# Row maxima transposed whole and split from PSUM; stacked low-rank weights made a step later

### Which function is being tuned?

```python
xn = _layernorm(x, axis=-1)
# attention
scores = jnp.einsum('bhtd,bhsd->bhts', q, k) * scale
probs = jax.nn.softmax(scores + causal, axis=-1)
y = jnp.einsum('bhts,bhsd->bhtd', probs, v)
# each of 8 experts, on all 4096 tokens
def expert(muW, gW, gqa, gqb, gs, uW, uqa, uqb, us, dW, dqa, dqb, ds, w):
    xe = x + w @ muW.T
    gate = jax.nn.silu(_fused_linear(xe, gW, gqa, gqb, gs, w))
    up = _fused_linear(xe, uW, uqa, uqb, us, w)
    return _fused_linear(gate * up, dW, dqa, dqb, ds, w)
# _fused_linear: x @ W.T plus a scaled mix of 8 rank-8 products
...
x = x + attention(xn) + ffn(xn)
```

### What does the change do?

Where the maxima are split, and when the stacked weights are made.

The f32 maxima (now in two buffers by turns) are transposed whole at x0b of the even step. VectorE splits them on 16 partitions of 128 from PSUM, behind its maximum of x1a, into a tile that three transfers carry to the three rows of the query stack. The rest after the first part stays in PSUM. The stacked weights' matmuls go from step 1 to step 2, their rounding on ScalarE with them, and finish_cat from the end of step 1 to step 3 behind x0b; so in step 3 the bank y_ps serves x2a alone and x1a and x1b go to max_ps. In step 5 the split of the second weight piece is done in two halves at two places instead of at one.

```diff
@@ -823,10 +821,8 @@
...
-        mx = sb("row_max", [P, HQ * BLK], F32)
-        mrest = sb("row_max_rest", [P, HQ * BLK], F32)
-        mparts = sb("row_max_parts", [P, 3, HQ * BLK], BF16)
-        m_t = sb("row_max_t", [3 * HQ * BLK, P], BF16)
+        mx = [sb(f"row_max{s}", [P, HQ * BLK], F32) for s in range(2)]
+        m_t = sb("row_max_t", [HQ * BLK, 3, P], BF16)
...
@@ -848,6 +844,9 @@
         def bank_of(t, at):
 
+            if t == 3:
+
+                return (y_ps if at == "x2a" else ma_ps), (2 if at in ("x2a", "x2b") else 1)
             if t % 2 == 1:
                 return (y_ps if at in ("x1a", "x2a") else ma_ps), (2 if at in ("x1a", "x1b", "x2a", "x2b") else 1)
             return (s_ps if at == "x2a" else ma_ps), (2 if at in ("x2a", "x2b") else 1)
@@ -862,7 +861,7 @@
...
-        m_turned_out = s_ps[0:3 * HQ * BLK, 0:P // 2].bitcast(BF16)
+        m_turned_out, m_rest = s_ps[0:HQ * BLK, 0:P], s_ps[0:HQ * BLK, P:2 * P]
@@ -949,8 +948,9 @@
                     if t % 2 == 0:
-                        sp.wait_ge(m_copied, quad + 1)
-                        sp.dma_start(q_st[q % 2][KS:KM].rearrange("j h t -> j (h t)").rearrange("j (n t) -> j n t", t=P), m_t[:]).then_inc(m_in, 16)
+                        sp.wait_ge(m_part, 4 * quad + 4)
+                        for j in range(3):
+                            sp.dma_start(q_st[q % 2][KS + j:KS + j + 1].rearrange("j h t -> j (h t)").rearrange("j (n t) -> j n t", t=P), m_t[:, j]).then_inc(m_in, 16)
...
@@ -1034,13 +1034,14 @@
-                def split_second(f, ws):
+                def split_second(f, ws, rows):
 
                     dve.wait_ge(piece_rounded, NP * f + 3)
-                    for rows, src, dst in ((GATE, 0, 1), (UP, 2, 3)):
-                        last = nc.vector.tensor_tensor(w[ws][rows, SL + dst * P:SL + (dst + 2) * P], raw[0][rows, src * P:(src + 2) * P],
-                                                       w[ws][rows, WX + src * P:WX + (src + 2) * P].bitcast(F32), ALU.subtract)
-                    last.then_inc(piece_split, 1)
+                    src, dst = (0, 1) if rows == GATE else (2, 3)
+                    v = nc.vector.tensor_tensor(w[ws][rows, SL + dst * P:SL + (dst + 2) * P], raw[0][rows, src * P:(src + 2) * P],
+                                                w[ws][rows, WX + src * P:WX + (src + 2) * P].bitcast(F32), ALU.subtract)
+                    if rows == UP:
+                        v.then_inc(piece_split, 1)
...
@@ -1049,26 +1050,26 @@
...
-                def maximum(quad, k, bank):
+                def maximum(quad, slot, k, bank):
 
                     x = k - k % 8 + BLOCK_OF[k % 8]
                     wd = (x % BLK + 1) * P
                     wait_first(dve, passed, row_scored, NBLOCK * quad + k + 1)
                     nc.vector.tensor_tensor_reduce(out=bank[:, 0:wd], in0=bank[:, 0:wd], in1=g["causal_bf"][:, TT - wd:TT],
                                                    scale=1.0, scalar=NEG, op0=ALU.add, op1=ALU.max,
-                                                   accum_out=mx[:, x:x + 1]).then_inc(maxed, 1)
+                                                   accum_out=mx[slot][:, x:x + 1]).then_inc(maxed, 1)
...
                 def split_max(quad):
 
-                    dve.wait_ge(maxed, NBLOCK * quad + NBLOCK)
-                    reached(dve, m_turned, quad)
-                    nc.vector.tensor_scalar(mparts[:, 0], mx[:], -1.0, None, ALU.mult).then_inc(m_part, 1)
+                    dve.wait_ge(m_turned, quad + 1)
+                    reached(dve, m_in, 48 * quad)
+                    nc.vector.tensor_scalar(m_t[:, 0], m_turned_out, -1.0, None, ALU.mult).then_inc(m_part, 1)
                     dve.wait_ge(m_part, 4 * quad + 1)
-                    nc.vector.scalar_tensor_tensor(mrest[:], mx[:], -1.0, mparts[:, 0], ALU.mult, ALU.subtract).then_inc(m_part, 1)
+                    nc.vector.scalar_tensor_tensor(m_rest, m_turned_out, -1.0, m_t[:, 0], ALU.mult, ALU.subtract).then_inc(m_part, 1)
                     dve.wait_ge(m_part, 4 * quad + 2)
-                    nc.vector.tensor_copy(mparts[:, 1], mrest[:]).then_inc(m_part, 1)
+                    nc.vector.tensor_copy(m_t[:, 1], m_rest).then_inc(m_part, 1)
                     dve.wait_ge(m_part, 4 * quad + 3)
-                    nc.vector.tensor_tensor(mparts[:, 2], mrest[:], mparts[:, 1], ALU.subtract).then_inc(m_part, 1)
+                    nc.vector.tensor_tensor(m_t[:, 2], m_rest, m_t[:, 1], ALU.subtract).then_inc(m_part, 1)
...
@@ -1083,19 +1084,21 @@
                     ahead = not (last and q == NQ - 1)
                     def attend(at):
                         if ahead:
-                            maximum(quad + 1, 8 * (t % 2) + ROWS_AT.index(at), bank_of(t, at)[0])
+                            maximum(quad + 1, (q + 1) % 2, 8 * (t % 2) + ROWS_AT.index(at), bank_of(t, at)[0])
                     if first:
                         weight(0, 0, 0)
                     attend("x0b")
+                    if t == 3 and not last:
+                        finish_cat(e + 1, 1 - ws)
+                    if t == 5 and not last:
+                        split_second(e + 1, 1 - ws, GATE)
                     attend("x1a")
                     if t % 2 == 0:
-                        dve.wait_ge(m_turned, quad + 1)
-                        reached(dve, m_in, 16 * quad)
-                        nc.vector.tensor_copy(m_t[:], m_turned_out).then_inc(m_copied, 1)
+                        split_max(quad)
                     attend("x1b")
+                    if t == 5 and not last:
+                        split_second(e + 1, 1 - ws, UP)
                     attend("x2a")
-                    if t == 5 and not last:
-                        split_second(e + 1, 1 - ws)
                     if t == 6 and not last:
                         scale_third(e + 1)
                     if t % 2 == 0 and not first:
...
@@ -1127,20 +1130,16 @@
                     attend("O1")
-                    if t == 1 and not last:
-                        finish_cat(e + 1, 1 - ws)
-                    if t % 2 == 1 and ahead:
-                        split_max(quad + 1)
...
@@ -1223,15 +1222,15 @@
                     attend("O0")
+                    if t == 2 and not last:
+
+                        reached(act, out_done, 2 * 8 * e)
+                        round_cat(e + 1, 1 - ws)
                     attend("LR")
                     if not (last and t == B - 1):
                         round_low(n + 1)
                     attend("O1")
                     if not last:
-                        if t == 1:
-
-                            reached(act, out_done, 2 * 8 * e)
-                            round_cat(e + 1, 1 - ws)
                         for p in ROUND_AT[t]:
                             round_piece(e + 1, 1 - ws, p)
...
@@ -1382,10 +1381,10 @@
-                def turn_max(quad):
+                def turn_max(quad, slot):
                     reached(pe, exped, NGROUP * quad)
-                    wait_first(pe, passed, m_part, 4 * quad + 4)
-                    nc.tensor.transpose(m_turned_out, mparts[:].rearrange("p j n -> p (j n)"), g["ident_bf"][:]).then_inc(m_turned, 1)
+                    wait_first(pe, passed, maxed, NBLOCK * quad + NBLOCK)
+                    nc.tensor.transpose(m_turned_out, mx[slot][:], g["ident"][:]).then_inc(m_turned, 1)
...
@@ -1430,17 +1429,19 @@
                             if at == "x2a" and t % 2 == 0:
-                                pe.wait_ge(m_copied, quad + 1)
+                                pe.wait_ge(m_part, 4 * quad + 4)
+                            if t == 3 and at == "x2a" and not last:
+                                pe.wait_ge(cat_ready, e + 2)
                             row_scores(quad + 1, (q + 1) % 2, k, *bank_of(t, at))
-                        if at == "x1a" and t % 2 == 0:
-                            turn_max(quad)
+                        if at == "x0b" and t % 2 == 0:
+                            turn_max(quad, q % 2)
                         if at in GROUP_AT[t % 2]:
                             group = GROUP_AT[t % 2][at]
                             if group == 0:
-                                pe.wait_ge(m_in, 16 * quad + 16)
+                                pe.wait_ge(m_in, 48 * quad + 48)
                             key_scores(quad, q % 2, group)
                         if at == "x1b" and t % 2 == 0 and not first:
-                            mix(quad - 1, e + 1 if t == 0 or last else e + 2)
+                            mix(quad - 1, e + 1 if t <= 2 or last else e + 2)
...
```

More of the change, by code:

```diff
@@ L262, in _ @@
                 split_weights(1)
-                dve.wait_ge(ident_in, 16)
-                nc.vector.tensor_copy(g["ident_bf"][:], g["ident"][:])
                 dve.wait_ge(const_in, 16 * len(g["consts"]) + 16)
@@ L837, in experts @@
         v_in, m_in, y_kept, passed = sem("v_in"), sem("m_in"), sem("y_kept"), sem("passed")
```

(16 more changed lines are left out.)

### What does the profiler show before the change?

How to read it: one execution, slowest core, us unless ns; L and a number is a source line. 1 busy time by engine, 2 the same in 40 slices (tenths; PEclk the granted TensorE clock), 3 DMA queues, 4 the chain that set the end, 5 groups by cost and what they waited for, 6 DMA issues and landing times. The chain is left out here.

```text
span 1513.3 us, 25349 instructions
## 1 busy us (share of the span) xinstructions
PE 1332.3 (88%) x6528; PEld 890.0 (59%) x6528; DVE 1007.5 (67%) x2360; ACT 706.4 (47%) x1186; POOL 734.5 (49%) x774
## 2 busy tenths in 40 slices
PE   6886999588999999999999999989999999999855
PEld 4664777255566656566566655555666566665533
DVE  6876778556766776677667766666777667676433
ACT  3555445244444545455454554444445455544411
POOL 1334222246555556565455556555555565555524
PEclk9998999699999999999999999999999999999977
DMA  5776222223223333232332333223332232222235
GB/s 178 214 201 191 64 64 77 78 73 92 81 72 96 104 81 86 88 98 82 88 89 80 90 101 91 80 74 90 103 88 72 90 101 86 79 83 62 70 115 200
DMA packets 106987, 149.56 MB, mean 99 GB/s; under 512 B 17441, under 2 KB 55457, under 8 KB 105697
## 3 DMA queue, kind: packets, MB, share of 16 engines
q1 hardware_dynamic: 105696, 143.80, 32.2%
q0 software_dynamic: 1152, 4.19, 0.7%
HBM read 109.40 MB, written 38.14 MB: 97 GB/s over the span
## 5 line engine op out<-in xcount | busy, mean ns | idle before, releaser
L1304 POOL TENSOR_TENSOR h<-h,scalar_rep 128x512 f32<-128x512 f32 (+1 forms) x128 | 165.1, 1290 | 469.8 <-DVE h L1116 415.7
L1199 ACT ACTIVATE prob<-score_ps 128x512 f32<-128x512 f32 x256 | 152.7, 596 | 426.9 <-PE score_ps L1397 425.3
L1057 DVE CUSTOM_DVE_ANT_0 max_ps<-max_ps,causal_bf 128x128 f32<-128x128 f32 (+3 forms) x411 | 209.7, 510 | 125.0 <-PE max_ps L1382 119.1
L84 PE MATMUL expert_gu<-x_hi,expert_w 128*128 128x512 f32 x384 | 191.0, 498 | 7.1 <-issue 7.1
L1382 PE MATMUL max_ps<-k_stack,q_stack 96*128 96x128 bf16 (+3 forms) x411 | 132.1, 321 | 65.6 <-DVE row_max L1057 62.4
L1264 POOL TENSOR_TENSOR eh_lo<-h,eh_hi 128x512 fp32r<-128x512 f32 (+1 forms) x128 | 161.2, 1280 | 15.5 <-ACT eh_hi L1155 12.5
L85 PE MATMUL expert_gu<-x_lo,expert_w 128*128 128x512 f32 x384 | 154.9, 403 | 0.0
L1382 PEld LDWEIGHTS max_ps<-k_stack,q_stack 96*128 96x128 bf16 x411 | 40.3, 98 | 193.8 <-DVE row_max L1057 122.1
L86 PE MATMUL expert_gu<-x_hi,expert_w 128*128 128x512 f32 x384 | 154.2, 402 | 0.0
L1397 PE MATMUL score_ps<-q_stack,k_stack 99*128 99x512 bf16 (+3 forms) x512 | 123.6, 302 | 4.7 <-ACT prob L1202 2.8
L84 PE MATMUL expert_out<-eh_hi,expert_w 128*128 128x512 f32 x256 | 110.6, 432 | 2.9 <-DVE eh_lo L1022 1.5
(11 more groups left out here) (193 smaller groups left out, 3200.1 us busy)
## 6 DMA issues: line engine op xcount, KB each, us to landing
soft_rep<-sw_scr SPq DMA_DIRECT2D x128, 128.0 KB
scalar_rep<-sw_scr SPq DMA_DIRECT2D x64, 256.0 KB, 3.6
qk_scr<-qk_split SPq DMA_DIRECT2D x64, 192.0 KB, 2.7
v_scr<-v_tok SPq DMA_DIRECT2D x8, 1024.0 KB, 3.9
v_stack<-v_scr SPq DMA_DIRECT2D x32, 256.0 KB, 3.2
y_scr<-low SPq DMA_DIRECT2D x32, 256.0 KB, 2.1
q_stack<-qk_scr SPq DMA_DIRECT2D x64, 96.0 KB
k_stack<-qk_scr SPq DMA_DIRECT2D x64, 96.0 KB
```

Of the source, the lines that this page charges most:

```text
L84: nc.tensor.matmul(out, w_hi, x_hi, start=start, stop=False)
L1057: nc.vector.tensor_tensor_reduce(out=bank[:, 0:wd], in0=bank[:, 0:wd], in1=g["causal_bf"][:, TT - wd:TT], scale=1.0, scalar=NEG, op0=ALU.a ...
L1199: nc.scalar.activation(o, s_ps[:], ACT.Exp, scale=SCALE).then_inc(exped, 1)
L1304: nc.gpsimd.tensor_tensor(h[c][rows], h[c][rows], srep[rows], ALU.mult).then_inc(scaled, 1)
```

### How long did it take before?

| | before |
|---|---|
| time, median of 3 | 1518.46 us (1516.44 to 1518.61) |
| time of the profiled execution | 1515.03 us |
| its span | 1513.3 us |
| TensorE busy | 1332.3 us (88%) |
| VectorE busy | 1007.5 us (67%) |
| ScalarE busy | 706.4 us (47%) |
| GpSimd busy | 734.5 us (49%) |

### Faster or slower?

The edit saved 4.7% of the run time.

| | before | after |
|---|---|---|
| time, median of 4 runs each | 1517.45 us | 1447.07 us |
| ratio after / before | | 0.9533, 95% interval 0.9511 to 0.9555 |
| span of the profiled execution | 1513.3 us | 1443.9 us |
| TensorE busy | 1332.3 us | 1313.3 us |
| span less TensorE busy | 181.0 us | 130.6 us |

The kernel became 4.7% faster, about 70 us; 1468 us was forecast, between 1454 and 1494. Of the 69.4 us between the two spans, 50.4 us are idle time of TensorE and 19.0 us are busy time, although the matmuls are the same 6528 in number.

A forecast was written before the change was run, and what follows sets the result against it. TensorE was taken to set the pace in the expert stage, idling mostly on the row maximum. From 1518 us, 62 us of waits came off and 12 us of new costs were added: 1468 us, between 1454 and 1494.

The forecast's parts named there:

- the three places: Row-maximum waits: odd step's end, 1.18 us; stacked weights finished ahead, 2.58; second piece split at once, 1.23; about 55 us.
- The prediction's sum: Whole kernel: 1518 us, less 62 us of row-maximum waits, plus 12 us of new costs, gives 1468 us.
- The new costs: Expert stage: 5 us for finishing stacked weights in step 3, 3 us for f32 transposes, 4 us for uncovered waits.
- Finishing the stacked weights in step 3: In step 3, one bank serving two more scores may hold TensorE about 0.7 us, 7 times, 5 us.
- the transposes in f32: Transposes of the row maxima on TensorE: about 0.1 us longer each in f32, 3 us in all.
- the new waits behind the faster TensorE: An allowance of 4 us for waits that the faster TensorE uncovers.
- The count behind the forecast: Row-maximum waits: some 24 quads at 1.18 us, 7 at 2.58 and 7 at 1.23, about 55 us.
- The way to be slower: First key score: negated maxima arrive later, 2.5 us in each of 32 quads, 80 us, about 1536 us; slower: chance 0.06.

### Why was the prediction too cautious?

**The main cause.** The kernel became about 70 us faster (1447.07 us where 1468 was forecast) because TensorE no longer waits for row maxima behind VectorE's split: that wait fell from 62.4 to 13.4 us, and with it went the stretches at half clock that followed the longest waits. The transposed maxima with their split at the new place do nearly all of it: with them alone the kernel was 3.9% faster, about 59 us, where all the changes, but for the rest of the split kept in SBUF, gave about 63 us beside the same kernel before.

**What was right.** The direction, and the three places: the split at the end of the odd step, the stacked weights just ahead of it, the second weight piece in one go. The prediction's sum, 62 us of waits less 12 us of new costs, forecast 50 us; TensorE's idle time fell by 50.4 us (181.0 to 130.6). That the two agree so closely is luck, as the costs below show.

**The step that failed** is the sum "1518 - 62 + 12 = 1468": it priced a gap at the gap's own length. TensorE's busy time fell too, from 1332.3 to 1313.3 us for the same count of matmuls, 19.0 us that have no term in the sum and are nearly all of the 21 us between forecast and measurement. In the kernel before, the 2.58 us gap of step 2 that ends at 768 us was followed by about 3.4 us at a granted clock of 0.50, over which the value matmuls (32 instructions in the trace) took 4.05 instead of 2.36 us. With the stacked weights alone made later, that gap was 1.17 us, no half clock followed it, and the kernel was 1.4% faster (about 21 us), although the waits had fallen by 9.1 us only. Summed over the stage, the clock lost while TensorE was busy was 26.5 us before and 14.1 us after, which is 12.4 of the 19.0 us; the other 6.6 us of busy time were not traced further.

**The new costs** were set at 12 us. Finishing the stacked weights in step 3 holds TensorE 0.4 us per expert, 3 us where 5 were set; the transposes in f32 take 9.1 us busy where those in bf16 took 7.5, 1.6 us where 3 were set; the new waits behind the faster TensorE stayed under 1 us in each group, where 4 were set in all. But 13.4 us of row_max waits remained, in part at the stage's start and in step 5 (0.45 us), where the sum had taken all 62 away: the two errors nearly cancel. The count behind the forecast was off as well, 24 waits of 1.18 us where the trace of the kernel before has 18, with three of 1.97 us beside them, but the sum went by the 62 us in all.

**What the prediction left unasked** is why a cast of 16 columns took 1.26 us. It began 0.04 us behind a subtraction on GpSimd and ended 0.03 us behind it. Of the 32 such casts in the kernel before, the 26 that began while GpSimd was subtracting took 1.15 to 1.26 us; the six that began ahead of a subtraction or had none near took 0.17 us. With the rest of the split moved from SBUF to PSUM, and only a guarding wait added, the cast took 0.17 us while GpSimd worked on, and the kernel before became 2.4% faster (1474.86 against 1512.03 us). The Trainium skill, SBUF — State Buffer, section "Who interferes with whom", says that a VectorE cast in a two-port mode and a GpSimd instruction exclude each other, and that a VectorE instruction with two SBUF inputs contends with a GpSimd one that reads SBUF. The trace agrees as far as it goes: the stretched cast had SBUF operands only (its mode is not in the trace), and in the changed kernel with the rest put back into SBUF the subtraction of two SBUF inputs took 1.39 instead of 0.28 us. GpSimd's work itself was not taken away in any run.

**Place or operand.** Either takes away most of the wait at the split, and together they add little: the changed kernel with the rest in SBUF took 1447.24 us, 0.9582 of the kernel before, and with it in PSUM, in another measurement, 1447.07 us, 0.9533 of it. By the ratios the operand is still worth about 7 us there; in the trace it is worth nothing, since the stretched split ends 1 us before the row score that needs it. In the kernel before, the operand alone gave about 36 us, and the new place together with the operand about 59. One reason is that the new place also takes the split out from behind the stacked weights, where the operand alone left a gap of 1.60 us and the two together 0.58. The place alone, with the operand in SBUF and all else as before, was not run.

**The way to be slower** that was named, a wait of 2.5 us in each of 32 quads for three transfers instead of one ahead of the first key score, came up once, with 0.7 us, at the stage's start: in all other quads no wait on these transfers shows.

**Parts that overlap.** The stacked weights alone gave about 21 us and the maxima alone about 59, but both together with the second piece, and the rest in SBUF, only 63: each of the two shortens the same 2.58 us gap (to 1.17 and to 0.58 us), and so takes away the same stretches at half clock.

### What carries over to other kernels?

When a small VectorE operation takes many times its size, look at what GpSimd does in the same microsecond, and try one operand in PSUM, the smallest edit here and worth 36 us by itself. Put what VectorE must do for a later stage behind the instruction that frees TensorE's bank and ahead of TensorE's longest run of other work. Price a gap of TensorE with the busy time behind it too: compare the same matmuls behind a long and a short gap.

### What did the runs show of the hardware?

The granted clock fell to 0.50 (1.2 GHz) behind some idle gaps of TensorE and not behind others of the same length. In the kernel before, half clock followed the one gap of 3.30 us in step 2, four of the six gaps of 2.56 to 2.58 us there (at 623, 768, 908 and 1193 us, not at 484 and 1054), and none of the eighteen of 1.08 to 1.18 us. In the kernel before with the rest of the split moved to PSUM it followed two of the six gaps of 1.58 to 1.61 us (at 612 and 889 us). Behind the gaps of 1.96 to 1.97 us it came after two of three in the kernel before, and after neither of two in the kernel before with the stacked weights made later. So the length of the gap alone does not decide, and what else does stays open here.

Whether a VectorE cast of 16 columns was stretched went by which of the two engines began first: it took 0.17 us when it began 0.01 us ahead of a GpSimd subtraction (five times), and 1.15 to 1.26 us when it began during one (26 times).

In f32, a transpose of 16 columns took 284 ns on TensorE (mean of 32), the bf16 one of 48 columns 235 ns, and the four split operations on 16x128 from PSUM 274 to 287 ns each (medians), against 174 to 183 ns for 128x16 where nothing stretched them.
